# A recommender tower with a cross network: a new order in the first step, three places for gathers, and the output in halves

### What does this kernel compute?

```python
e = stack([tbl_f[ids[:, f]] for f in range(39)], axis=1)      # 512 x 39 x 16
xk, outs = e, []
for W in (f0, f1, f2):                                        # 39*39 x 128, then 128*39 x 128 twice
    z = einsum('bfd,bgd->bfgd', e, xk).reshape(b, -1, d)
    xk = einsum('bpd,pm->bmd', z, W)
    outs.append(xk)
z = sum(concatenate(outs, axis=1), axis=-1)                   # 512 x 384
h = maximum(concatenate([z, dense_ctx], axis=1) @ W_top1 + b_top1, 0)
h = maximum(h @ W_top2 + b_top2, 0)
y = h @ W_top3                                                # 512 x 1
```

### Which lines change?

In step 0 the rows of a tile are made after its pair sums (tile 0) or some chunks later (tiles 1 and 2), with another PSUM place for tile 0; the expansion of tile 1 by VectorE follows all five weight pieces begun ahead of the steps, and that of tile 2 moves from place 2 to 4. The spreading of tile 1 moves from places 2 and 3 to 4 and 5 on TensorE, and its sums one place later; VectorE's and ScalarE's own places for copies, pairs and rests become separate tables. In the first chunk of each tile TensorE waits for the rest of x1 only before the third product. Step 1's pair products and sums stand at places 22 to 27 and 24 to 29. Step 3's gathers go into three places of step 1, the later weights are loaded once step 3's x0 has come in, GpSimd makes two of four rests of h1 in place of three, and `h2[:, 1]`, the last products and the copy of y go in halves, the first copy on ScalarE.

```diff
--- before.py
+++ after.py
@@ -89,22 +89,25 @@
 AT_SUM = [7, 10, 13, 16, 19, 22, 25]
 AT_R0 = 29
 AT_ROWS_FIRST = 16
-AT_MULTIPLY_FIRST = [18, 20, 21, 22, 24, 25, 26]
-AT_SUM_FIRST = [21, 22, 23, 25, 26, 27, 28]
+AT_MULTIPLY_FIRST = [22, 23, 24, 24, 25, 26, 27]
+AT_SUM_FIRST = [24, 25, 26, 27, 28, 28, 29]
 AT_MULTIPLY_SECOND = [7, 9, 11, 13, 15, 17, 19]
 AT_SUM_SECOND = [10, 13, 15, 17, 19, 21, 24]
 
 
 
 FIRST_ADDS_AT = {5: 4, 8: 7}
-AT_EXPAND = 2
-TILE_ROWS_AT = {2: 1, 4: 2}
-TILE_SPREAD_AT = {2: 1, 11: 2}
-TILE_SPREAD_ON_AT = {3: 1, 12: 2}
-TILE_PAIRS_AT = {3: 1, 12: 2}
-TILE_PAIRS_ON_AT = {4: 1, 13: 2}
-TILE_SUMS_AT = {6: 1, 15: 2}
-TILE_SUMS_ON_AT = {7: 1, 17: 2}
+AT_EXPAND = 4
+TILE_ROWS_AT = {4: 1, 12: 2}
+TILE_SPREAD_AT = {4: 1, 11: 2}
+TILE_SPREAD_ON_AT = {5: 1, 12: 2}
+TILE_COPIES_AT = {2: 1, 11: 2}
+TILE_ROWS_COPIED_AT = {2: 1, 12: 2}
+TILE_PAIRS_AT = {2: 1, 12: 2}
+TILE_PAIRS_ON_AT = {3: 1, 13: 2}
+TILE_SUMS_AT = {7: 1, 15: 2}
+TILE_SUMS_ON_AT = {8: 1, 17: 2}
+TILE_RESTS_AT = {5: 1, 17: 2}
 
 
 def w1_piece(i):
@@ -115,6 +118,10 @@
     if isinstance(s, int) and s < 2:
         return AT_MULTIPLY_SECOND if s else AT_MULTIPLY_FIRST
     return AT_MULTIPLY
+
+
+def chunks_at(places, at):
+    return [c for c in range(PAIR_CHUNKS) if places[c] == at]
 
 
 def rows_at(s):
@@ -140,13 +147,14 @@
 
 FIRST_GATHERS_AT = [
     [[(1, tuple(range(SPT)))], [], [(2, (0, 1, 2, 3))], [(2, (4, 5))], [(2, (6, 7))], []],
-    [[(3, (0, 1))], [(3, (2, 3))], [(3, (4, 5))], [(3, (6, 7))], [(4, (0, 1))], [(4, (2, 3))]],
+    [[(3, (0, 1, 2))], [(3, (3, 4))], [(3, (5, 6, 7))], [], [(4, (0, 1))], [(4, (2, 3))]],
 ]
 AT_FOLD, AT_X2 = 2, 3
 AT_S = 8
-FIRST_S_AT = {25: 0, 28: 1}
+FIRST_S_AT = {26: 0, 29: 1}
 R1_LATE = 2
-H1_ON_POOL = 3
+HALVES = [slice(0, BATCH // 2), slice(BATCH // 2, BATCH)]
+H1_ON_POOL = 2
 
 
 def program(nc, ids, offsets, table, identity, spread, w0_upper, w0_lower, w1, w2, dense, wt1,
@@ -249,6 +257,7 @@
 
 
         h_ps, h2_ps, r2_ps = [rows_ps, x1_ps, y_ps[1], y_ps[2]], y_ps[3:], y_ps[0]
+        out_ps = [s_ps[0:1, 0:BATCH // 2], rows_ps[0:1, 0:BATCH // 2]]
         scratch = [nc.dram_tensor(f"x0_scratch{i}", [FIELDS + AGAIN, GROUPS * P], f32).ap()
                    for i in range(2)]
 
@@ -342,6 +351,12 @@
 
             return (y_ps[0] if t == 0 else s_ps)[0:GF, 0:P]
 
+        def rows_place(t):
+
+            if t == 0:
+                return y_ps[Y_BANKS - 1][:, 0:FIELDS]
+            return x1_ps[:, GROUPS * P:GROUPS * P + FIELDS]
+
         def shifted_place(c):
 
             if c < FIRST_CHUNKS:
@@ -458,6 +473,7 @@
             to_scratch_and_back(2, 0, 1)
             diag(2, 0, 1)
             to_scratch_and_back(3, 1, 1)
+            sp.wait_ge(x0_loaded, loads_to(3))
             load_later()
             with sp.Fori(2, STEPS // 2) as k:
                 diag(k * 2 - 1, 1, k - 1)
@@ -471,7 +487,7 @@
             for i in range(len(W2_LOADS) - 1):
                 cols = slice(W2_LOADS[i] * W2_FIELDS * CROSS, W2_LOADS[i + 1] * W2_FIELDS * CROSS)
                 sp.dma_start(w2_raw[:, cols], w2[:, cols]).then_inc(w2_loaded[i], 16)
-            sp.wait_ge(y_ready, 1)
+            sp.wait_ge(y_ready, 2)
             sp.dma_start(out, y_sb[:, :]).then_inc(out_written, 16)
             sp.wait_ge(out_written, 16)
 
@@ -584,8 +600,7 @@
 
             def copy_tile_rows(t):
                 act.wait_ge(transposed_first, t + 1)
-                nc.scalar.activation(x0_rows[:, 0, t, 0:FIELDS],
-                                     x1_ps[:, GROUPS * P:GROUPS * P + FIELDS],
+                nc.scalar.activation(x0_rows[:, 0, t, 0:FIELDS], rows_place(t),
                                      ACT.Copy).then_inc(rows_copied, 1)
 
             def round_tile(t):
@@ -637,10 +652,10 @@
                         if is_first(s):
                             if at + W1_BEGUN < Y_CHUNKS:
                                 round_w1(at + W1_BEGUN)
-                            if at in TILE_ROWS_AT:
-                                copy_tile_rows(TILE_ROWS_AT[at])
-                            if at in TILE_SPREAD_AT:
-                                copy_rep(TILE_SPREAD_AT[at])
+                            if at in TILE_ROWS_COPIED_AT:
+                                copy_tile_rows(TILE_ROWS_COPIED_AT[at])
+                            if at in TILE_COPIES_AT:
+                                copy_rep(TILE_COPIES_AT[at])
                             if at in TILE_SUMS_ON_AT:
                                 round_tile(TILE_SUMS_ON_AT[at])
                         if has(s, 1):
@@ -665,11 +680,11 @@
                                      ACT.Copy).then_inc(w1_hi_ready, 1)
 
             copy_rep(0)
-            act.wait_ge(ones_set, 1)
-            copy_tile_rows(0)
             round_w1(0)
             round_w1(1)
             round_tile(0)
+            act.wait_ge(ones_set, 1)
+            copy_tile_rows(0)
             for i in range(2, W1_BEGUN):
                 round_w1(i)
             run_steps(act, step)
@@ -714,6 +729,8 @@
             act.wait_ge(h2_made, 1)
             nc.scalar.activation(h2[:, 0, :], h2_ps[0][:, :], ACT.Relu,
                                  bias=bt2_sb[:, 0:1]).then_inc(h2_ready[0], 1)
+            act.wait_ge(y_made, 1)
+            nc.scalar.activation(y_sb[:, HALVES[0]], out_ps[0], ACT.Copy).then_inc(y_ready, 1)
 
         @block.vector
         def _(dve):
@@ -870,20 +887,19 @@
                                 multiply_tile(TILE_PAIRS_AT[at], 0, FIRST_CHUNKS)
                             if at in TILE_PAIRS_ON_AT:
                                 multiply_tile(TILE_PAIRS_ON_AT[at], FIRST_CHUNKS, PAIR_CHUNKS)
+                            if at in TILE_RESTS_AT:
+                                rest_of_tile(TILE_RESTS_AT[at])
+                                sum_tile(TILE_RESTS_AT[at])
                             if at in FIRST_ADDS_AT:
                                 add_product(FIRST_ADDS_AT[at])
-                            if at in TILE_SUMS_ON_AT:
-                                rest_of_tile(TILE_SUMS_ON_AT[at])
-                                sum_tile(TILE_SUMS_ON_AT[at])
-
                         n, before = s * GROUPS + t, (par * GROUPS + t + 1) % 2
                         if c == AT_FOLD and (t or not isinstance(s, int) or s):
                             fold(n - 1, before)
                         if c == AT_X2 and (t or not isinstance(s, int) or s):
                             make_x2(n - 1, before)
                         if has(s, 1):
-                            if at in multiplies_at(s):
-                                multiply_pairs(s + 1, 1 - par, multiplies_at(s).index(at))
+                            for i in chunks_at(multiplies_at(s), at):
+                                multiply_pairs(s + 1, 1 - par, i)
                             if at == sums_at(s)[-1]:
                                 rest_of_x1(s + 1, 1 - par)
                             if at == AT_R0:
@@ -902,10 +918,9 @@
             rest_of_tile(0)
             rest_of_w1(1)
             sum_tile(0)
-            rest_of_w1(2)
+            for i in range(2, W1_BEGUN):
+                rest_of_w1(i)
             expand_tile(1)
-            for i in range(3, W1_BEGUN):
-                rest_of_w1(i)
             run_steps(dve, step)
 
             fold(TILES - 1, (TILES - 1) % 2)
@@ -953,10 +968,11 @@
                 nc.vector.tensor_tensor(h1_lo[:, m, :], h1[:, m, :], h1_hi[:, m, :],
                                         ALU.subtract).then_inc(h1_lo_ready[1], 1)
             dve.wait_ge(h2_made, 2)
-            nc.vector.tensor_scalar(h2[:, 1, :], h2_ps[1][:, :], bt2_sb[:, 1:2], 0.0,
-                                    ALU.add, ALU.max).then_inc(h2_ready[1], 1)
-            dve.wait_ge(y_made, 1)
-            nc.vector.tensor_copy(y_sb[:, :], s_ps[0:1, :]).then_inc(y_ready, 1)
+            for half in HALVES:
+                nc.vector.tensor_scalar(h2[:, 1, half], h2_ps[1][:, half], bt2_sb[:, 1:2], 0.0,
+                                        ALU.add, ALU.max).then_inc(h2_ready[1], 1)
+            dve.wait_ge(y_made, 2)
+            nc.vector.tensor_copy(y_sb[:, HALVES[1]], out_ps[1]).then_inc(y_ready, 1)
 
         @block.tensor
         def _(pe):
@@ -990,11 +1006,15 @@
                     wait_chunk_used(pe, c + Y_CHUNKS - Y_BANKS, n - 1)
                 if isinstance(s, int) and s == 0 and t == 0:
                     pe.wait_ge(w1_lo_ready, c + 1)
+                    if c == Y_BANKS - 1:
+                        pe.wait_ge(rows_copied, 1)
                 y = y_bank(c)[:, 0:width]
                 w = slice(c * YF * CROSS, c * YF * CROSS + width)
                 hi, lo = x1_hi[:, par, t * P:(t + 1) * P], x1_lo[:, par, t * P:(t + 1) * P]
                 mm(y, hi, w1_hi[:, w], start=True, stop=False)
                 mm(y, hi, w1_lo[:, w], start=False, stop=False)
+                if is_first(s) and c == 0:
+                    pe.wait_ge(x1_lo_ready, t + 1)
```

(29 more changed lines are left out.)

### Where does the old version spend its time?

How to read it: one execution, slowest core, us unless ns; L and a number is a source line. 1 busy time by engine, 2 the same in 40 slices (tenths; PEclk the granted TensorE clock), 3 DMA queues, 4 the chain that set the end, 5 groups by cost and what they waited for, 6 DMA issues and landing times.

```text
span 644.7 us, 13355 instructions
## 1 busy us (share of the span) xinstructions
PE 631.3 (98%) x2671; PEld 485.6 (75%) x2671; DVE 560.6 (87%) x1431; ACT 548.0 (85%) x1912; POOL 370.2 (57%) x330
## 2 busy tenths in 40 slices
PE   7899989999999999999999999999999999999998
PEld 6767767777777777777777777777777777787675
DVE  4987999988989889898899988989889889898993
ACT  3768878898998989989899898998989989899882
POOL 6865857565666656666567665666655666333002
PEclk9999999999999999999999999999999999999999
DMA  6132252123021220212302123032130221300300
GB/s 195 48 107 94 69 149 95 27 79 97 15 92 31 73 100 12 92 38 66 100 12 92 39 65 99 12 92 67 37 99 11 92 62 44 97 4 15 133 2 0
DMA packets 30508, 42.76 MB, mean 66 GB/s; under 512 B 16966, under 2 KB 25918, under 8 KB 28019
## 3 DMA queue, kind: packets, MB, share of 16 engines
q1 hardware_dynamic: 24725, 41.18, 20.1%
q0 software_dynamic: 5632, 1.35, 2.9%
q10 hardware_dynamic: 130, 0.00, 0.0%
HBM read 39.23 MB, written 1.91 MB: 64 GB/s over the span
## 4 chain that ended last, share of the span: by engine, by line
PE 89%; POOL 3%; ACT 2%; DMA 2%; DVE 1%; issue 1%; SPq 1%; POOLq 0%; DVEq 0%; ACTq 0%
PE y_ps L997 21%; PE y_ps L996 21%; PE y_ps L998 21%; PE x_ps L982 14%; PE s_ps L1008 5%; POOL gathered L501 2%; POOL S L543 1%; ACT prod L621 1%; PE y_ps L1138 1%; PE y_ps L1137 1%; PE y_ps L1136 1%; DMA x_shifted<-x_scratch 1%; DVE acc_v L817 0%; PE y_ps L1143 0%; DMA gathered<-in_table,rows_sb 0%
## 5 line engine op out<-in xcount | busy, mean ns | idle before, releaser
L621 ACT ACTIVATE prod<-y_ps,x_rows 128x128 f32<-128x128 f32 x1216 | 339.7, 396 | 45.7 <-PE y_ps L998 33.2
L996 PE MATMUL y_ps<-w_hi,x_hi 128*128 128x512 f32 (+1 forms) x640 | 308.2, 482 | 0.9 <-ACT x_hi L594 0.7
L511 POOL TENSOR_TENSOR acc_g<-acc_g,prod 128x512 f32<-128x512 f32 x126 | 170.1, 1350 | 170.8 <-ACT prod L621 169.4
L997 PE MATMUL y_ps<-w_lo,x_hi 128*128 128x512 f32 (+1 forms) x640 | 249.6, 390 | 0.0
L998 PE MATMUL y_ps<-w_hi,x_lo 128*128 128x512 f32 (+1 forms) x640 | 249.0, 389 | 0.0
L810 DVE SCALAR_TENSOR_TENSOR acc_v<-y_ps,x_rows,acc_v 128x128 f32<-128x128 f32 x768 | 215.5, 343 | 3.9 <-PE y_ps L998 0.8
L501 POOL DMA_INDIRECT gathered<-in_table,rows_now x152 | 162.3, 1068 | 48.7 <-issue 28.8
L817 DVE TENSOR_TENSOR acc_v<-acc_v,prod 128x512 f32<-128x512 f32 (+1 forms) x192 | 135.7, 707 | 49.7 <-ACT prod L621 49.0
L996 PEld LDWEIGHTS y_ps<-w_hi,x_hi 128*128 128x128 f32 x640 | 120.4, 188 | 43.8 <-ACT x_hi L594 0.9
L997 PEld LDWEIGHTS y_ps<-w_lo,x_hi 128*128 128x128 f32 x640 | 120.7, 189 | 39.7
L998 PEld LDWEIGHTS y_ps<-w_hi,x_lo 128*128 128x128 f32 x640 | 120.2, 188 | 25.6
(11 more groups left out here) (122 smaller groups left out, 347.1 us busy)
## 6 DMA issues: line engine op xcount, KB each, us to landing
x_shifted<-x_scratch SPq DMA_DIRECT2D x20, 1228.5 KB
x_rep<-x_scratch SPq DMA_DIRECT2D x21, 175.5 KB
x_diag<-x_rows SPq DMA_DIRECT2D x176, 7.5 KB
gathered<-in_table,rows_now POOLq DMA_INDIRECT x152, 2.6
S<-in_w SPq DMA_DIRECT2D x9, 256.0 KB, 5.0
w_raw<-in_w SPq DMA_DIRECT2D x1, 1344.0 KB, 7.6
x_scratch<-gathered SPq DMA_DIRECT2D x21, 58.5 KB
w_raw<-in_w SPq DMA_DIRECT2D x1, 960.0 KB, 4.9
```

Source lines behind the costliest of these rows:

```text
L511: nc.gpsimd.tensor_tensor(acc_g[:, tp, 0:width], acc_g[:, tp, 0:width], prod[:, SLOT[c], 0:width], ALU.add).then_inc(g_op, 1)
L621: last = nc.scalar.activation(into[:, i * CROSS:(i + 1) * CROSS], y_bank(c)[:, i * CROSS:(i + 1) * CROSS], ACT.Copy, scale=x0_rows[:, par, ...
L996: mm(y, hi, w1_hi[:, w], start=True, stop=False)
L997: mm(y, hi, w1_lo[:, w], start=False, stop=False)
```

### How long did it take before?

| | before |
|---|---|
| time, median of 3 (lowest to highest) | 646.36 us (646.17 to 647.09) |
| profiled execution: its time, and its span in the profile | 646.51 us, 644.7 us |
| TensorE busy (matmul) | 631.3 us (98%) |
| VectorE busy | 560.6 us (87%) |
| ScalarE busy | 548.0 us (85%) |
| GpSimd busy | 370.2 us (57%) |
| granted TensorE clock, all 40 slices | 9 (90% or more of full speed) |

### Did it help?

Run time went down by 0.9%.

The kernel after takes 641.81 us (median; 641.32 to 642.30), the kernel before 647.11 us beside it (646.17 to 649.32): ratio 0.991 with a 95% interval of 0.9891 to 0.9929, so 0.7 to 1.1% faster. The profiled execution takes 641.32 us with a span of 639.5 us, before 646.51 us and 644.7 us. TensorE's busy time is unchanged (631.4 us after, 631.3 us before): the change took idle time away, not work.

The account below looks back on a forecast made before the run. The prediction took TensorE, busy 98% of the span, to bound the kernel. Savings of 1.5 us in step 0 and 0.8 and 0.7 us at the end made 3.0 us, giving 643.4 us, between 641.8 and 645.3 us.

Parts of the forecast that it names:

- The middle steps are untouched, only the two ends can pay: TensorE's idle time lies in the first step, up to about 52 us, and the last layers; only there can time go.
- Step 0, forecast 1.5 us saved: First step: up to 3.0 us of TensorE idle can go, less about 1 us of new idle; net about 1.5 us.
- The waits of 0.85 and 0.78 us for expanded tiles: Step 0, before chunks 3 and 5: TensorE idle behind VectorE's tile expansions, part of the 3.0 us that can go.
- The wait for the first pairs of step 1: End of step 0: TensorE idle 1.39 us behind these pairs, part of the 3.0 us that can go by asking later.
- new idle time ahead of step 1: Last pair sum for step 1 now stands behind chunk 29, whose products ScalarE makes before rounding; cost about 1 us.
- The end, forecast 1.5 us saved: Last layers: 0.8 us from moving a subtraction off GpSimd and about 0.7 us from halving y.
- Moving one rest of h1 from GpSimd: The end: GpSimd's third subtraction released the last six products at 638.55; two there and two on VectorE save 0.8 us.
- The halves: The end: halving y overlaps half of a 0.75 us ReLU and half of the 0.68 us copy, about 0.7 us.
- The other side: VectorE, not the order, sets step 0; late work costs 2.5 us more than saved: 647.4 us; same 0.12, slower 0.04.

### Why was the prediction right in direction and short in size?

The forecast saved 3.0 us (643.4 us from 646.36 us); the change saved 5.3 us (641.81 us against 647.11 us beside it). The main cause of the measured gain, with 2.2 to 2.5 us of it, is that the change removed a stall in step 2, near 85 us, that the forecast did not know of. The kernel before lost 2.29 us there: TensorE stood idle for 1.37 us behind the first pair product for step 3 and for 0.92 us behind the addition that makes an x2, the second layer's output of a tile. The pair product was late because the shifted x0 of step 3 came 1.11 us after VectorE wanted it. The x2 stands right behind it on VectorE and took 1.83 us, 0.28 us in the kernel after; what made it long stays open.

- **"The middle steps are untouched, only the two ends can pay": wrong, and the step that failed.** The change moves step 3's gathers and puts the later weights behind step 3's x0, and both act in step 2. Between the start of step 1 and the end of the stall the kernel after gains 2.50 us. With these two parts alone the kernel took 644.38 us against 646.57 us (ratio 0.9962). Without them, all else changed, it took 644.01 us against 646.50 us, and 1.35 and 0.92 us of idle time stood in step 2 again. The two differences, 2.2 and 2.5 us, make 4.7 of the 5.3 us. The profile before had it in two places: a page slice of TensorE at 8 among slices at 9 (the sixth), and a total of 2.8 us for the pairs in two waits, where the forecast had counted one of 1.39 us.
- **Which of the two parts: either, in the traces kept.** With the weights alone behind x0, x0 landed 7.4 us after its request in place of some 9.3 us, and the kernel took 644.10 us (ratio 0.9977). With the gathers alone in three places, the request went out at 75.27 us in place of 76.30 us, and it took 644.64 us (ratio 0.9983). In both traces TensorE has no wait in step 2. So the two are not added up: each alone clears a delay of 1.11 us. The earlier gathers have little room: they put the request 9.56 us ahead of the moment at which VectorE wants x0 (8.15 us in the kernel before), and in the run with the end alone the transfer beside the weights took 10.5 us.
- **Step 0, forecast 1.5 us saved: met by the times and by this pair of traces, in part by luck.** Without the two parts of step 3 the gain was 2.5 us; less the 0.96 us of the end, 1.5 us is left for step 0, with about 1 us of uncertainty to either side. In the two traces compared here step 1 starts 1.41 us earlier, but the trace before is the latest of its kind: with the old order step 1 starts at 51.43 to 52.43 us in four traces whose clock did not fall in step 0, with the new one at 51.02 to 51.73 us in three, 0.7 us apart by their means.
- **The terms of step 0 came out otherwise than forecast.** The waits of 0.85 and 0.78 us for expanded tiles went (0.36 to 0.83 us each in the other three traces with the old order). The wait for the first pairs of step 1 did not: it is 1.42 to 1.43 us with the new order, and 1.39, 0.81, 0.81 and 0.84 us with the old. In the trace before, VectorE itself waited there for x0 (1.20 us); after, it works without a gap from 37 to 41 us and reaches the product at 40.28 us, so its own order sets this wait, as the forecast had feared. The new idle time ahead of step 1 was put at about 1 us and is 0.89 us. A term that the forecast lacked is the wait for the rounded x1 ahead of the very first chunk: 0.74 us with the old order, 0.21 us with the new.
- **The end, forecast 1.5 us saved: the mechanism holds, the size does not.** With the end alone the stretch behind the last x2 shrank from 45.98 to 45.02 us, the same 0.96 us as in the kernel after. Moving one rest of h1 from GpSimd gave 0.65 us up to the second ReLU of h2 (43.41 to 42.76 us from the last x2; forecast 0.8). The halves gave 0.31 us (2.57 to 2.26 us from that ReLU to the request that writes y; forecast 0.7): a half is not half the time. The ReLU of 0.75 us became two that take 0.88 us together, and the copy of 0.68 us became 0.37 us on ScalarE and then 0.41 us on VectorE.
- **The other side (VectorE, not the order, sets step 0 and the time is 647.4 us): did not come.** VectorE is full from 20 to 24 us in both kernels, and TensorE still went from 3.22 to 3.94 us of busy time there.

The sum in the profiled executions: 1.41 (step 0), 2.50 (steps 1 and 2), 0.95 (the end) and 0.3 behind the request that writes y make 5.2 us. Of the 2.50 us, 0.2 us is not assigned to a wait.

### What carries over to other kernels?

List a kernel's waits over the whole span before putting a change down to the part that its first lines touch: a total with "2 times" is two places, and each has to be found in time. A load that nobody needs soon still costs when it is requested right behind one that is needed; ask of each late transfer both when it was requested and what shared its road. Two remedies for one delay don't add up. And one pair of traces gives one difference: here the start of step 1 moved by 1.0 us between traces with the same order of step 0.

### What did the runs show of the hardware?

Transfers requested one behind the other on the same queue shared the road: with 1,668 KB of later weights requested 0.9 us behind it, the shifted x0 (1228.5 KB) took 9.3 us (kernel before), 9.5 us (kernel after without the two parts of step 3) and 10.5 us (the end alone); without, it took 6.7 us (kernel after), 7.4 us (weights behind x0 alone) and 8.5 us (both parts of step 3 alone). The Trainium skill, "DMA: Bandwidth & Descriptors", section "Issuing engines are not separate DMA queues", has the transfers of all issuing engines run on the same 16 DMA engines and interleave; these traces agree, here for two transfers of one issuing engine.

A short stall can cost twice. With the end alone, one idle time of 1.73 us in step 2 was followed by a granted clock of 0.50, the 1.2 GHz level, from 88 to 90 us. In the kernel after without the two parts of step 3, two idle times of 1.35 and 0.92 us were followed by the same level from 89 to 91 us, and the clock was back at 1.00 at 92 us. From one product of x2 with the rows of x0 to the next (88.31 to 99.25 us) this execution took 10.94 us, the kernel before at full clock 9.65 us (89.03 to 98.68): 1.3 us more. The Trainium skill, "TensorE: Matmul & The Clock Gate", section "What's actually happening", names these two levels and has the chip pick one by how busy TensorE was of late; the trace agrees, though the kernel before with idle times as long (1.37 and 0.92 us) kept its clock in its profiled execution.
